# Shorter runs and narrower windows in a graph stage, with its matrix product and statistics inside the loop

## What was changed

The steps of the loop are now plain runs of 128 edges, 782 of them, each with its own window of 64 nodes. The window begins at the first `dst` of the run, with a lower bound of 8k - 80 for run k and an upper bound of 6208. The interleaving, the store of edge rows to DRAM, their gather and the way of the window numbers through DRAM are gone; the window numbers and edge columns are turned by TensorE. Edges outside their window would set a flag, and the general pass, now ahead of the loop, would add just those (its body and the old one are left out of the diff). The accumulator is zeroed by GpSimd. The one-hot matrices, the products and the additions are 64 nodes wide, in 3 PSUM banks where there were 5. Since run k can only write from node 8k - 80 on, a Hamilton block can be computed as soon as the loop has passed it: blocks 0 to 10 are computed, copied and measured inside the loop, and only blocks 11 (512 nodes) and 12 (128 nodes) stay behind it. Histogram chunks come every 11 steps, not 12, and two pieces of index work on VectorE (`last_keys`, `changes`) move behind the batch statistics.

```diff
-    ROWB = -(-(FULL + 1 + NT + 1) // P)
-    STEPS = FULL + 1 + NT
-    HS = 13
+    GS = FULL + (REST > 0)
+    ROWB = -(-GS // P)
+    HS = 16
     TURNS = 32
-    GS = 2 * HS * TURNS
     RG, RS, OS = 8, 32, 14
     RB = RS // RG
-    assert STEPS <= GS and GS + OS <= ROWB * P and GS % RG == 0
+    assert REST > 0 and GS + HS <= ROWB * P
+    RC = 26 * (D + P)
+    WN, SLACK = 64, 80
+    SLOPE, WTOP = P * N // E1, NP - WN
     WW = 4
-    assert (NT - 1) % WW == 0
+    CB = -(-NP // (WW * P))
+
+    def ready(b):
+
+        return -(-(WW * P * (b + 1) + SLACK) // SLOPE)
+
+    def landing(g):
+
+        return 16 * (RG * (g // RB) + min(RG, GS - g * RG))
...
-    HSTEP = 12
+    HSTEP = 11
...
-        onehot = regC[:, RS * D:RS * D + OS * P].rearrange("p (s d) -> p s d", s=OS)
-        assert RS * D + OS * P <= 2 * HS * (D + P)
+        onehot = regC[:, RS * D:RS * D + OS * WN].rearrange("p (s d) -> p s d", s=OS)
...
-            return bank[s % SB][:, 0:D]
-
-        SB = 5
+            return bank[s % SB][:, 0:KD * WN]
+
+        SB = 3
+
+        FLAG = 3 * P + 8
+        assert ROWB - 4 <= 3
+
+        def block_bank(b, m):
+
+            return bank[(0 if b == CB - 1 else SB) + m]
+
+        PE_BLOCK, ACT_BLOCK, DVE_BLOCK = SB + 1, SB + 5, SB + 12
+        woven = [b for b in range(CB) if ready(b) + DVE_BLOCK < GS]
+        rest = [b for b in range(CB) if ready(b) + DVE_BLOCK >= GS]
+        assert rest == [CB - 2, CB - 1]
...
+                for to, a in ((edi, dst), (esi, src), (eww, edge_weight)):
+                    sp.dma_start(to[:, 0:ROWB - 1, :], a[0:fb * P].rearrange("(c p e) -> p c e", p=P, e=P)).then_inc(s_edge, 16)
+                    sp.dma_start(to[0:FULL - fb, ROWB - 1, :], a[fb * P:FULL * P].rearrange("(p e) -> p e", e=P)).then_inc(s_edge, 16)
+                    sp.dma_start(to[FULL - fb:FULL - fb + 1, ROWB - 1, 0:REST], a[FULL * P:E1].rearrange("(a e) -> a e", a=1)).then_inc(s_edge, 16)
...
-            sp.wait_ge(s_rows, 1)
-            sp.dma_start(rows_d.rearrange("(c p) w -> p c w", p=P), erow[:, :, :, :].rearrange("p c q e -> p c (q e)")).then_inc(s_rowsd, 16)
...
-            sp.wait_ge(s_win, 1)
-            with nc.allow_non_contiguous_dma(reason="896 window numbers"):
-                sp.dma_start(win_d.rearrange("(c p) -> p c", p=P), jki[:, :]).then_inc(s_wind, 16)
-            sp.wait_ge(s_wind, 16)
-            sp.dma_start(wins[:, :, 0:HS], win_d[0:2 * TURNS * HS].rearrange("(o a s) -> o a s", o=1, s=HS)).then_inc(s_wind, 16)
...
-            pool.wait_ge(s_iku, 1)
-            pool.wait_ge(s_rowsd, 16)
-            for c in range(ROWB):
-                pool.indirect_dma_start(strow[:, c, :, :].rearrange("p q e -> p (q e)"), None, rows_d,
-                                        bass.IndirectOffsetOnAxis(ap=iku[:, c:c + 1], axis=0)).then_inc(s_strow, 16)
+            pool.memset(regB[:, :], 0.0).then_inc(s_zacc, 1)
+
+            pool.wait_ge(s_uns, 1)
+            uns = pool.value_load(unsorted[0:1, 0:1], min_val=0, max_val=1)
+            with pool.If(uns > 0):
...
+            def gnn_copy(b):
+
+                w = min(512, NP - b * 512)
+                act.wait_ge(s_bo, b + 1)
+                for m in range(KD):
+                    ins = act.activation(gnn[:, m, b * 512:b * 512 + w], block_bank(b, m)[:, 0:w], ACT.Copy)
+                ins.then_inc(s_bc, 1)
+
             act.wait_ge(s_lof, 1)
             act.wait_ge(s_ham, 64)
             up = {step_up(i): i for i in range(PB)}
             up_turned = {step_up(i) + PE_UP: i for i in range(PB)}
             down_turned = {step_down(i) + PE_DOWN: i for i in range(PB)}
+            blocks = {ready(b) + ACT_BLOCK: b for b in woven}
             for k in range(GS):
+                if k in blocks:
+                    gnn_copy(blocks[k])
...
+            dve.wait_ge(s_edge, 16 * 9)
+            v.mark(dve.tensor_scalar(esf, esi, float(N - 1), 0.0, ALU.min, ALU.max))
+            v(dve.tensor_copy(edf, edi))
+            v(dve.tensor_scalar(wv[:, :], pidf[:, :], float(SLOPE), float(-SLACK), ALU.mult, ALU.add))
+            v(dve.tensor_tensor(wv[:, :], wv[:, :], edf[:, :, 0], ALU.max))
+            v(dve.tensor_scalar(wv[:, :], wv[:, :], 0.0, float(WTOP), ALU.max, ALU.min))
+            v(dve.tensor_tensor(edf, edf, each(wv[:, :], P), ALU.subtract))
+            dve.sem_inc(s_dl, 1)
+            v(dve.tensor_scalar(etmp, edf, 0.0, float(WN - 1), ALU.max, ALU.min))
+            v(dve.tensor_tensor(etmp, etmp, edf, ALU.is_equal))
+            dve.tensor_reduce(disorder[:, :], etmp, AX.XY, ALU.min).then_inc(s_dis, 1)
...
-            WALK = 3
-            for c in range(WALK):
-                stats(c)
-                if c:
-                    norms(c - 1)
-
+            stats(0)
+
+            for b in range(2):
+                dve.wait_ge(s_tr, 1)
+                w = min(4 * P, ROWB * P - b * 4 * P)
+                ins = dve.tensor_copy(step_src[:, b * 4 * P:b * 4 * P + w], bank[1 + b][:, 0:w])
+            ins.then_inc(s_idx, 1)
+            for q in range(1, 3):
+                dve.wait_ge(s_tr, q + 1)
+                v.mark(dve.tensor_copy(stcol[:, q, 0:4 * P], bank[1 + 2 * q][:, :]))
+                v.mark(dve.tensor_copy(stcol[:, q, 4 * P:ROWB * P], bank[2 + 2 * q][:, 0:(ROWB - 4) * P]))
+            dve.wait_ge(s_wt, 1)
+            v.mark(dve.tensor_copy(wins[:, 0:4 * P], bank[0][0:1, :]))
             dve.wait_ge(s_ik, 1)
-            v(dve.tensor_scalar(disorder[:, :], bank[0][:, ROWB:ROWB + 1], 1.0, None, ALU.min))
+            v.mark(dve.tensor_copy(wins[:, 4 * P:ROWB * P], bank[7][0:1, 0:(ROWB - 4) * P]))
+            v(dve.tensor_scalar(disorder[:, :], bank[7][:, FLAG:FLAG + 1], float(P) - 0.5, None, ALU.is_lt))
             dve.tensor_copy(unsorted[:, :], disorder[:, :]).then_inc(s_uns, 1)
 
-            v(dve.tensor_tensor(ikf[:, :], pidf[:, :], bank[0][:, 0:ROWB], ALU.subtract))
-            v(dve.scalar_tensor_tensor(ikf[:, :], ikf[:, :], disorder[:, :], bank[0][:, 0:ROWB], ALU.mult, ALU.add))
-            dve.tensor_copy(iku[:, :], ikf[:, :]).then_inc(s_iku, 1)
-            v(dve.tensor_tensor(jkf[:, :], pidf[:, :], ikf[:, :], ALU.subtract))
-            v(dve.tensor_scalar(jkf[:, :], jkf[:, :], float(NT - 1), float(P), ALU.min, ALU.mult))
-            dve.tensor_copy(jki[:, :], jkf[:, :]).then_inc(s_win, 1)
-            for c in range(WALK, LOADS):
+            for c in range(1, LOADS):
                 stats(c)
                 norms(c - 1)
             norms(LOADS - 1)
 
-            dve.wait_ge(s_rowsd, 16)
-            v.mark(dve.memset(regB[:, 0:2 * RD], 0.0))
-            v.mark(dve.memset(regB[:, 3 * RD:], 0.0))
-            dve.wait_ge(s_strow, 16 * ROWB)
-            for c in range(ROWB):
-                ins = dve.tensor_scalar(strow[:, c, 1, :], strow[:, c, 1, :], jkf[:, c:c + 1], None, ALU.subtract)
-            ins.then_inc(s_dl, 1)
-            for q in range(3):
-                dve.wait_ge(s_tr, q + 1)
-                v.mark(dve.tensor_copy(stcol[:, q, 0:4 * P], bank[1 + 2 * q][:, :]))
-                v.mark(dve.tensor_copy(stcol[:, q, 4 * P:ROWB * P], bank[2 + 2 * q][:, 0:(ROWB - 4) * P]))
+            dve.wait_ge(s_uns, 1)
+            dve.wait_ge(s_zacc, 1)
...
+            uns = dve.value_load(unsorted[0:1, 0:1], min_val=0, max_val=1)
+            with dve.If(uns > 0):
+                u = Chain(dve, s_uv)
+                u(dve.tensor_copy(winf, wins))
+                dve.sem_inc(s_usel, 1)
...
             def weighted(k):
 
-                return dve.tensor_scalar(onehot[:, k % OS, :], iof[:, :], stcol[:, 1, k:k + 1],
+                return dve.tensor_scalar(onehot[:, k % OS, :], iof[:, 0:WN], stcol[:, 1, k:k + 1],
                                          stcol[:, 2, k:k + 1], ALU.is_equal, ALU.mult).then_inc(s_sel, 1)
 
-            v.mark(dve.memset(regB[:, 2 * RD:3 * RD], 0.0))
...
+            def gnn_stats(b):
+
+                w = min(512, N - b * 512)
+                dve.wait_ge(s_bc, b + 1)
+                for m in range(KD):
+                    ins = dve.bn_stats(stb[:, m, b:b + 1, :].rearrange("p a s -> p (a s)"), gnn[:, m, b * 512:b * 512 + w])
+                ins.then_inc(s_bn, 1)
...
-                h, s = k // HS, k % HS
-                if s == 0:
-                    dve.load(regs, wins[0:1, h, 0:HS])
-                w = dve.snap(regs[s], min_val=0, max_val=(NT - 1) * P)
+                if k % HS == 0:
+                    dve.load(regs, wins[0:1, k:k + HS])
+                w = dve.snap(regs[k % HS], min_val=0, max_val=WTOP)
                 dve.wait_ge(s_step, k + 1)
                 dve.wait_ge(s_acc, k + SB)
-                dve.tensor_tensor(acc[:, :, bass.ds(w, P)], acc[:, :, bass.ds(w, P)],
+                dve.tensor_tensor(acc[:, :, bass.ds(w, WN)], acc[:, :, bass.ds(w, WN)],
                                   slot(k).rearrange("p (k n) -> p k n", k=KD), ALU.add).then_inc(s_acc, 1)
-                weighted(k + OS)
```

(167 more changed lines are left out.)

102 lines of the change are left out of this document (15 added, 87 removed).

## The computation

```python
def gnn(x, weight, gamma, beta, edge_weight, src, dst):      # first stage
    support = x @ make_octonion_mul(weight)                  # 256 x 256, "Hamilton"
    out = segment_sum(edge_weight[:, None] * support[src], dst, num_segments=N)
    out = (out - mean(out, 0)) * rsqrt(var(out, 0) + 1e-5) * gamma + beta
    return tanh(out)

x = x + gnn(layernorm(x), ...)
x = x + ffn(layernorm(x)[None], ..., edge_index)[0]
# ffn: GAT scores over edge_index plus self loops -> layernorm -> top 2 of 4 experts, softmax;
#      out = sum_e gate_e * (gelu(x @ W1[e] + b1[e]) @ W2[e] + b2[e])
```

## Where the time went without the edit

| what | value |
|---|---|
| time, median of 3 runs | 2508.14 us (2507.88 to 2511.07) |
| profiled execution: time; span | 2512.92 us; 2511.1 us |
| PE, weight load, DVE, ACT, POOL busy | 68%, 57%, 46%, 40%, 68% of the span |
| chain that ended last, by engine | POOL 65%, issue 21%, PE 6%, DVE 3%, DMA 3%, ACT 2% |
| chain, by line | L621 33%, L656 30%, L1498 2% |
| granted TensorE clock, mean | 0.826 of full speed |

### One profiled run, no edit

How to read it: one execution, slowest core, us unless ns; L and a number is a source line. 1 busy time by engine, 2 the same in 40 slices (tenths; PEclk the granted TensorE clock), 3 DMA queues, 4 the chain that set the end, 5 groups by cost and what they waited for, 6 DMA issues and landing times.

```text
span 2511.1 us, 32377 instructions
## 1 busy us (share of the span) xinstructions
PE 1706.5 (68%) x8846; PEld 1425.8 (57%) x8846; DVE 1160.7 (46%) x3554; ACT 1011.3 (40%) x3213; POOL 1705.0 (68%) x1741
## 2 busy tenths in 40 slices
PE   1455565666556556557699999998999898880044
PEld 0355555555555555554497777776767676660033
DVE  7777766666666666665542122212121212212265
ACT  5455546555645655500652333332232223320033
POOL 1777777777777777773067777777777777777440
PEclk9877778777787777888759999998999899995577
DMA  9833333333333333334032222222121212121557
GB/s 294 226 100 100 99 100 101 102 102 100 103 101 100 102 101 101 111 108 121 31 83 59 50 56 47 42 56 55 33 56 33 56 33 56 33 64 23 188 198 289
DMA packets 150480, 239.20 MB, mean 95 GB/s; under 512 B 44265, under 2 KB 105093, under 8 KB 150208
## 3 DMA queue, kind: packets, MB, share of 16 engines
q0 software_dynamic: 68704, 120.91, 20.0%
q1 hardware_dynamic: 81632, 116.71, 13.4%
HBM read 175.16 MB, written 62.34 MB: 95 GB/s over the span
## 4 chain that ended last, share of the span: by engine, by line
POOL 65%; issue 21%; PE 6%; DVE 3%; DMA 3%; ACT 2%; SPq 0%; POOLq 0%; DVEq 0%; ACTq 0%
POOL regC L621 33%; POOL grow L656 30%; PE bank L1498 2%; PE bank L1529 1%; PE bank L1600 1%; POOL grow L670 1%; PE bank L1520 1%; DMA regB<-x_d 1%; ACT regB L747 1%; ACT regA L685 1%; PE bank L1511 1%; DMA x_d<-regA 1%; DVE regC L917 0%; PE bank L1598 0%; DMA out_dram<-regB 0%
## 5 line engine op out<-in xcount | busy, mean ns | idle before, releaser
L621 POOL DMA_INDIRECT regC<-x_d,regE x832 | 836.2, 1005 | 269.4 <-issue 253.3
L656 POOL DMA_INDIRECT grow<-node_d,srt x784 | 759.9, 969 | 239.0 <-issue 239.0
L1475 PE MATMUL bank<-regC 128*128 128x128 f32 x3328 | 591.7, 355 | 456.7 <-DMA regC<-x_d,regE 455.1
L1475 PEld LDWEIGHTS bank<-regC 128*128 128x128 f32 x3328 | 561.5, 265 | 475.3 <-DMA regC<-x_d,regE 472.2
L1095 DVE TENSOR_TENSOR regB<-regB,bank 128x256 f32 x832 | 347.2, 417 | 365.9 <-PE bank L1475 350.9
L702 ACT ACTIVATE ol<-iof,sint 128x128 bf16<-128x128 f32 x1024 | 397.9, 389 | 264.0 <-PE bank L1440 226.4
L1551 PE MATMUL bank<-regB,regC 128*128 (+2 forms) x1600 | 395.9, 401 | 57.1 <-ACT ol L791 57.1
L1561 PE MATMUL bank<-regC,ol 128*128 128x256 f32 x1568 | 391.6, 394 | 0.5 <-ACT ol L791 0.5
L1551 PEld LDWEIGHTS bank<-regB,regC 128*128 128x128 f32 x1600 | 305.0, 200 | 137.8 <-ACT ol L791 66.1
L791 ACT ACTIVATE ol<-bank,b1s 128x256 f32<-128x256 f32 (+1 forms) x400 | 176.5, 475 | 485.9 <-PE bank L1562 476.6
L1561 PEld LDWEIGHTS bank<-regC,ol 128*128 128x128 f32 x1568 | 298.5, 196 | 73.1 <-issue 31.9
(11 more groups left out here) (299 smaller groups left out, 1246.4 us busy)
## 6 DMA issues: line engine op xcount, KB each, us to landing
y_d<-regA SPq DMA_DIRECT2D x49, 512.0 KB, 3.0
regB<-y_d SPq DMA_DIRECT2D x27, 512.0 KB, 5.8
regC<-x_d,regE POOLq DMA_INDIRECT x832
x_d<-regA SPq DMA_DIRECT2D x14, 896.0 KB, 6.0
grow<-node_d,srt POOLq DMA_INDIRECT x784, 2.4
sums_d<-regA SPq DMA_DIRECT2D x32, 384.0 KB, 3.2
regA<-in_x_dram SPq DMA_DIRECT2D x12, 896.0 KB, 11.5
regC<-y_d SPq DMA_DIRECT2D x21, 512.0 KB, 6.8
```

What stands on the lines that cost most here:

```text
L621: pool.indirect_dma_start(rows[:, k % RS, :], None, x1_d, bass.IndirectOffsetOnAxis(ap=step_src[:, k:k + 1], axis=0)).then_inc(s_row[g % R ...
L656: pool.indirect_dma_start(gslot(h)[:, t, :], None, node_d, bass.IndirectOffsetOnAxis(ap=srcu[:, h * HT + t:h * HT + t + 1], axis=0)).then_ ...
L1475: ins = pe.matmul(slot(k)[:, m * P:(m + 1) * P], rows[:, k % RS, m * P:(m + 1) * P], onehot[:, k % OS, :], start=True, stop=True)
```

## Timing with the edit

Faster: a run takes 3.5% less time than it did.

| | before | after |
|---|---|---|
| time, median of 4 runs | 2509.61 us | 2420.37 us (2417.45 to 2429.27) |
| ratio to before, 95% interval | | 0.9649 (0.9631 to 0.9667) |
| profiled execution: time; span | 2512.92; 2511.1 us | 2429.27; 2427.5 us |
| PE, weight load, DVE, ACT, POOL busy | 68, 57, 46, 40, 68% | 74, 62, 41, 42, 69% |
| granted TensorE clock, mean | 0.826 | 0.720 |

What follows compares the result with a forecast made beforehand. The prediction took the kernel, where the change acts, as bound by GpSimd issuing gathers. Savings of 65 + 6 + 38 + 5 + 1 = 115 us took 2508 to 2393 us, range 2372 to 2412.

Steps and rivals of the forecast that it cites:

- GpSimd paces the loop and the other engines have room: Gather loop: GpSimd issuing gathers sets 1.308 us a step, other engines have room; fifty steps fewer save 65 us.
- The rival in which woven blocks, three banks and closer histograms make TensorE or VectorE pace the loop: Gather loop: 782 steps at 1.46 us take 1142 us, kernel ends at 2518 us; chance of slower 0.02.
- the tail: Behind the loop: 38 us saved on Hamilton products, 5 us on the flag and the last group's steps.
- 38 us for the blocks: Behind the loop: two of 13 Hamilton blocks stay, about 4.4 us of 43.18, so 38 us go.
- 5 us for the flag and the last steps: Behind the loop: flag no longer read there, last group 6 short steps for 8 long ones; 5 us saved.
- the duration of a gather: Gather loop: old pace kept, narrower products and additions off the path, shorter VectorE work making some gathers a little shorter, 6 us.
- 6 us for shorter gathers: Gather loop: estimated allowance for shorter VectorE work; the mean gather of 1005 ns leaves room for not much more.
- The start: Before the first gather: edge rows' traffic goes from the 13.89 us store, VectorE waits for transposes before most norms; 1 us gain.

## Afterwards

### Why the prediction was right in direction and 27 us too low

**The outcome.** The kernel went from 2509.6 to 2420.4 us for two reasons. The loop is paced by GpSimd's gathers, and 50 of 832 are gone: 50 x 1.310 = 65.5 us. And 11 of 13 Hamilton blocks left the path for the inside of the loop: from the last gather to tanh it is 20.4 us instead of 63.3. Of these 108 us about 29 were given back by longer gathers, 37 ns each, and nearly 6 were won at the start. (The two profiled executions differ by 83.6 us, the medians by 89.2; the stretch behind tanh varies by 7 us between executions of the changed kernel.) The longer gathers come from the narrower windows: with windows of 128 nodes again and everything else as changed, the kernel took 2389.5 us, 31 us less and within the range of 2372 to 2412 us that was forecast.

**Right: GpSimd paces the loop and the other engines have room.** The 782 gathers still stand back to back with 0.30 us of issue between them; waits for free slots of the ring came to 1.2 us in all. The rival in which woven blocks, three banks and closer histograms make TensorE or VectorE pace the loop at 1.46 us a step did not come about: it is 1.347 us, and the three cost the loop nothing that shows. With all of them kept and only the windows wide, a gather took 999 ns in the mean, less than the 1005 before the change; with all blocks put back behind the loop the gathers were not shorter (1049 ns against 1042).

**Right: the tail.** 38 us for the blocks and 5 us for the flag and the last steps were forecast, and 42.9 us came, in these parts: the Hamilton products on the path went from 43.18 to 5.76 us, and the time from the last gather to the first of them from 14.8 to 9.2 us. Not foreseen was that TensorE works off the last steps at a granted clock of 0.50, the lower of its two levels (1.2 of 2.4 GHz): a step took 0.88 us there, where it had taken 0.69. With wide matmuls alone the whole stretch took 16.1 us and not 20.4.

**The step that failed: the duration of a gather.** The prediction took the old pace as given, called the narrower products and additions off the path, and allowed 6 us for shorter gathers, since VectorE would have less to do. They became 28.7 us longer in sum. What a gather loses does not go by how busy VectorE is, but by whether one particular operation is running at the moment the gather starts. The sort's minimum and maximum, 128x512 float32 with both inputs in SBUF, take 0.69 us; a gather that starts inside one took 1206 ns in the mean, the others 951. The one-hot operation is short (0.31 us) and cost next to nothing: gathers that started inside it and no sort operation took 953 ns.

The prediction also said that a mean gather of 1005 ns leaves room for not much more than those 6 us. The trace of the kernel before says otherwise (duration ns: shortest, median, longest):

```profile
L621 POOL DMA_INDIRECT regC<-x_d,regE x832: 942/949/1840, 66.9 to 1155.4; - x167
```

Against a median of 949 ns, the mean of 1005 holds 832 x 0.056 = 47 us of delay. So the effect was there before the change, and could grow or shrink; with the sort operations halved it shrank to a mean of 979 ns.

**Why more gathers were held up.** One sort operation comes every second step while VectorE works through landed rows. A held-up gather (here: one that started inside a sort operation and took over 1.0 us) ended 0.82 us after the sort operation did, and the next gather starts 0.30 us later. That is 0.69 + 0.82 + 0.30 = 1.81 us after the sort operation began. If the next sort operation begins before that, it is running when the next gather starts, and that gather is held up too.

Before, the time from one sort operation to the next was 1.81 us (the median in such stretches), just too long: 131 gathers were held up, and none directly after another. With additions of 286 ns for 417 and at a clock of 0.55, where TensorE sets the pace of those two steps, it is 1.71 us. The next gather then starts 0.10 us into the next sort operation and takes 1.40 us. 194 gathers were held up, 102 of them directly after another; in each of these 102 cases the next sort operation came less than 1.78 us after the last, and whenever it came later the next gather was not held up. Against an undisturbed gather of 0.946 us the held-up ones lost 71.5 us, which is 91 ns for each of the 782 gathers; before it was 43.9 us, or 53 ns for each of 832. The difference is about the 37 ns by which the mean gather became longer.

The other runs fit. With VectorE's operations wide again and TensorE still slow, the time between sort operations was 1.81 us, no held-up gather followed another, and the mean fell to 1000 ns (2391.9 us). With wide matmuls alone, TensorE being fast again and VectorE's operations short, it was mostly 1.51 us: a held-up gather followed another 113 times, but mostly started 0.30 us into the sort operation and took only 1.21 us, so that the mean was 1024 ns (2409.5 us). With everything wide it was 999 ns (2389.5 us). With the sort operations cut in halves, spread over all steps, it was 979 ns (2376.8 us). This last run shows the cause by experiment; the condition of 1.81 us is read from the traces, where it holds for every held-up gather of every run with whole sort operations, but no run moved the time between sort operations and nothing else.

The Trainium skill has this lock on the page "SBUF — State Buffer", section "SBUF: two separate sides": VectorE and GpSimd share a port pair that an operation with two SBUF inputs, or one in a two-port mode, takes for its whole length, in the first case only against a GpSimd operation that reads SBUF. The traces agree for the sort operations: a held-up gather goes on when they end. Two inputs are not needed: around the first gathers an operation of 128x1024 with one input tensor (0.69 us) held up a gather in the same way, to 1.12 us. Which mode it ran in no trace shows. The same section of the Trainium skill says that a GpSimd operation, too, keeps the pair for its whole length. Here 135 sort operations started inside a gather that was not itself held up, and took 0.686 us in the mean, as they do elsewhere. So the span of a gather is not such a hold; the measurement decides.

**The start.** 1 us was forecast, 5.7 came. The last store of normalised rows landed in 4.22 us instead of 13.89, and ScalarE's normalisation ended 6.4 us later (56.7 for 50.3 us), because VectorE first waited for the transposes. Both were named in advance, and the first was undervalued. That the store was faster because the edge rows' traffic had gone is likely, but no run tests it.

**The TensorE clock was not foreseen at all.** It is worth 4 us behind the loop, and in the loop it matters through the rhythm: with VectorE narrow, the higher clock of the wide matmuls took the mean gather from 1042 to 1024 ns; with VectorE wide, it made no difference (999 against 1000 ns).

### What to carry to other kernels

Where GpSimd's indirect DMAs pace a loop, look at what VectorE is doing when each of them starts, not at how busy it is: count the long ones and line them up with VectorE's longer operations between SBUF tensors. Compare the time from one such operation to the next with its own length plus what a held-up gather and its issue need behind it (here 0.69 + 1.12 us): when it is shorter, one held-up gather brings the next. A median well below the mean in the gathers' durations tells that some are held up already. Making off-path work shorter can cost time by shifting the rhythm; cutting the sort operations, 0.69 us long, into halves was worth over 40 us here though it added work. A width that nothing on the path needs can be left wide until a run has shown that the narrow one is no slower.

### What the runs showed of the hardware

- An undisturbed indirect gather of 128 rows of 1 KB takes GpSimd 0.95 us and 0.30 us of issue, in all kernels here. One that starts while VectorE runs a minimum or maximum of 128x512 float32 from SBUF to SBUF (0.69 us) ends no earlier than 0.82 us after that operation, which made it mostly 1.40 us long in the changed kernel. Operations of 128x1024 with one input tensor (0.69 us) did the same. Additions with an input in PSUM and batch statistics of 0.68 us did not (948 and 947 ns), nor did short one-hot operations but for a few hundredths of a us.
- Only the start of a gather is open to this: sort operations that start inside an undisturbed one neither lengthen it nor, by and large, become longer (0.686 us in the mean of 135).
- Halving the columns of the loop's matmuls (128x128 to 128x64, float32) took the granted clock in the loop from 0.78 to 0.55 of full speed, and one matmul took 402 ns for 355: fewer columns went with a lower clock and a longer matmul. Sending the same 64 columns twice brought the clock back to 0.79 and the matmul to 346 ns.
- The stretch from the first tanh to the first gather of the second stage took 105.4 or 112.85 us in two executions of one kernel, with a clock of 0.63 or 0.54 in most of it. Why the clock differed is open.
